# A two-layer graph convolution: the weight product of a tile cut in two, one part set inside the next tile's gather products, and ScalarE's normalisation put ahead of its copies

**Trace summary.** One profiled execution on the slowest core, in us unless ns is written; L12 is line 12 of the kernel. 1 busy time (PEld: TensorE's weight loads), 2 busy tenths in 40 slices (PEclk: granted clock), 3 DMA queues, 4 the chain that ended last, 5 costly groups with the idle time before them and its releaser, 6 DMA issues. The chain is left out here.

```text
span 1838.9 us, 52089 instructions
## 1 busy us (share of the span) xinstructions
PE 1381.2 (75%) x17518; PEld 955.6 (52%) x17519; DVE 805.8 (44%) x1275; ACT 939.0 (51%) x3075; POOL 1199.4 (65%) x1273
## 2 busy tenths in 40 slices
PE   5547888888888768888888888882667666666665
PEld 4324556565666445556666666551444444444444
DVE  7741121111112102222222222232888888888887
ACT  6622223322332233333433343332789988898895
POOL 5157667777777376666666666616777777777760
PEclk9988999999999989999999999995788888888888
DMA  8669999999999598998898898838999999999991
GB/s 267 234 216 323 340 328 330 330 334 337 332 330 340 177 328 304 326 322 318 312 331 322 313 328 320 315 133 289 316 357 351 350 349 349 346 349 354 349 337 59
DMA packets 136451, 567.57 MB, mean 309 GB/s; under 512 B 29943, under 2 KB 32079, under 8 KB 136393
## 3 DMA queue, kind: packets, MB, share of 16 engines
q0 software_dynamic: 96720, 479.66, 73.0%
q1 hardware_dynamic: 32563, 67.72, 10.6%
q10 hardware_dynamic: 7110, 19.43, 3.1%
HBM read 516.60 MB, written 50.12 MB: 308 GB/s over the span
## 5 line engine op out<-in xcount | busy, mean ns | idle before, releaser
L969 POOL DMA_INDIRECT ring_c<-table,slot_c x788 | 748.2, 950 | 350.1 <-issue 233.4
L1453 POOL DMA_INDIRECT ring<-table,slot_g x417 | 414.4, 994 | 130.6 <-issue 118.9
L1015 ACT ACTIVATE slot_c<-cidx 128x8 int32 (+1 forms) x104 | 21.3, 208 | 691.6 <-DMA ring_c<-table,slot_c 667.7
L1595 ACT ACTIVATE ring<-ring,weight x1152 | 279.1, 335 | 0.6
L1867 DVE TENSOR_TENSOR ring<-ring,ps_w 128x3120 f32 x72 | 242.7, 3399 | 4.2 <-ACT ps_w L1574 1.7
L1212 DVE TENSOR_TENSOR hots<-iota_w,cdl 128x192 f32<-128x192 bf16 (+1 forms) x204 | 71.6, 367 | 368.7 <-PE ps_sum1a L1174 120.2
L1157 PE MATMUL ps_yb<-weights,sum_tb 128*128 128x512 f32 (+1 forms) x576 | 206.4, 517 | 0.0
L1701 PE MATMUL ps_acc<-ring,hot_f 128*32 128x195 f32 x3136 | 160.3, 348 | 50.9 <-DVE ring L1867 46.7
L1157 PE MATMUL ps_ya<-weights,sum_ta 128*128 128x512 f32 (+1 forms) x576 | 193.8, 493 | 0.0
L1157 PEld LDWEIGHTS ps_yb<-weights,sum_tb 128*128 128x128 f32 x576 | 114.4, 203 | 86.1 <-issue 80.0
L1701 PEld LDWEIGHTS ps_acc<-ring,hot_f 128*32 128x32 f32 x3136 | 99.2, 115 | 112.3 <-DVE ring L1867 83.5
(11 more groups left out here) (380 smaller groups left out, 1754.9 us busy)
## 6 DMA issues: line engine op xcount, KB each, us to landing
ring_c<-table,slot_c POOLq DMA_INDIRECT x788
table<-weights SPq DMA_DIRECT2D x25, 396.0 KB, 7.5
table<-nodes SPq DMA_DIRECT2D x25, 384.0 KB, 3.9
table<-nodes ACTq DMA_DIRECT2D x25, 384.0 KB
turned_table<-weights SPq DMA_DIRECT2D x25, 384.0 KB
nodes<-in_x ACTq DMA_DIRECT2D x24, 384.0 KB
turned_g<-turned_table SPq DMA_DIRECT2D x24, 384.0 KB
out_x<-nodes SPq DMA_DIRECT2D x24, 384.0 KB
```

The source lines that it names most:

```text
L969: eng.indirect_dma_start(out=ring[:, k, :], out_offset=None, in_=table, in_offset=bass.IndirectOffsetOnAxis(ap=slot[t][:, at:at + 1], axis ...
L1015: eng.activation(slot[t][:, :], cidx[:, ds(q, 1), t * CS // 2:(t + 1) * CS // 2].rearrange("p a c -> p (a c)"), ACT.Copy).then_inc(slot_re ...
L1453: eng.indirect_dma_start(out=ring[:, b * RB + at * FROW:b * RB + (at + 1) * FROW], out_offset=None, in_=table3, in_offset=bass.IndirectOff ...
L1595: last = eng.activation(head, head, ACT.Copy, scale=weight[:, c, h:h + 1])
```

**Old kernel.**

- median of 3 runs: 1842.23 us (1838.16 to 1847.03)
- profiled execution: 1840.74 us, span 1838.9 us
- TensorE matmul busy: 1381.2 us (75%)
- GpSimd busy: 1199.4 us (65%)
- ScalarE / VectorE busy: 939.0 / 805.8 us
- DMA, mean over the span: 309 GB/s
- gathers of the convolutions: 788, 748.2 us busy, 350.1 us idle ahead of them

**Task.**

```python
def gcn_conv(x, edge_index, W, b, n_nodes):        # run twice, W1 then W2, relu between
    loop = jnp.arange(n_nodes)
    src, dst = concat(edge_index[0], loop), concat(edge_index[1], loop)
    deg = segment_sum(ones, dst)
    norm = rsqrt(deg)[src] * rsqrt(deg)[dst]
    msg = (x @ W.T)[src] * norm[:, None]
    return segment_sum(msg, dst) + b
...
h = relu(layernorm(x))                             # x: 3125 x 768 float32, 50000 edges sorted by dst
x = x + gcn_conv(relu(gcn_conv(h, W1, b1)), W2, b2)
h = relu(layernorm(x))
x = x + graph_attention(h, src, dst)               # 12 heads of 64
```

**Modification.**

`weigh` is split into `weigh_half`. `weigh_early` does the 512-column part of tile j-1 between the second and the third unit of tile j (in the last tile, which has two units, between the first and the second); the 256-column part stays where `weigh` was. On ScalarE, `norm` comes before `lay_own`; the first convolution has no `norm` there. No operation is added to the computation or taken from it.

```diff
@@ ScalarE, step(j, par)
                                 conv_quads(eng, j, follow)
-                                if not isinstance(j, int) or j + 1 < NT:
-                                    lay_own(j + 1, 1 - par)
                             if not first and has(j, 2):
                                 norm(j - 2)
+                            if has(j, 0) and (not isinstance(j, int) or j + 1 < NT):
+                                lay_own(j + 1, 1 - par)
                             if not first and has(j, 0) and (not isinstance(j, int) or j + 1 < NT):
                                 reload(j + 1)
@@ TensorE
-                        def weigh(jj):
+                        def weigh_half(jj, half):
+                            c0, n = HALVES[half]
+                            for k in range(KB):
+                                last = eng.matmul(ps_y[:, c0:c0 + n], turned(jj)[:, k, :], w[:, k, c0:c0 + n], start=(k == 0), stop=(k == KB - 1))
+                            return last
+
+                        def weigh_early(jj):
                             eng.wait_ge(s_w[layer], 80)
                             eng.wait_ge(s_tr, jj + 1)
+                            eng.wait_ge(s_b, jj + 1)
+                            eng.sem_inc(passed, 1)
+                            weigh_half(jj, 0)
+
+                        def weigh(jj):
                             if is_last(jj):
+                                eng.wait_ge(s_tr, jj + 1)
...
-                            eng.wait_ge(s_b, jj + 1)
-                            for c0, n in HALVES:
-                                for k in range(KB):
-                                    last = eng.matmul(ps_y[:, c0:c0 + n], turned(jj)[:, k, :], w[:, k, c0:c0 + n], start=(k == 0), stop=(k == KB - 1))
-                            last.then_inc(s_y, 1)
+                            weigh_half(jj, 1).then_inc(s_y, 1)
@@ TensorE, visit(q) in step(j, par)
                                     for s in range(units_of(j)):
+                                        if s == min(2, units_of(j) - 1) and has(j, 1):
+                                            weigh_early(j - 1)
                                         eng.wait_ge(hot_ready[s], q + 1)
```

**Effect.** The edit saved 1.6% of the run time.

The kernel became faster: 1811.96 us median of 3 runs (1810.83 to 1813.60) against 1842.23, a ratio of 0.9842 (95% interval 0.9808 to 0.9876), which is about 29 us. The forecast was 1820 us.

A forecast was written before the change was run, and what follows sets the result against it. GpSimd's gather issue was taken to bound the first convolution, its waits for TensorE to slow the second. The second's tiles would save 1.0 us each, 24 us in all, of which 22 was taken: 1820 us, range 1802 to 1839.

The forecast's parts named there:

- this block held back the places of the ring: Second convolution: features, turn and whole product delay the release of ring places; GpSimd waits 60.5 us, 3.5 a tile.
- turn's wait for ScalarE: Second convolution, TensorE: earlier landing of the last rows should shrink this wait for features_out, 32.1 us, 1.9 a tile.
- the ceiling: Second convolution: reaching only the first one's 334 GB/s makes a tile 22.2 us, 1.0 us less, 24 us in all.
- norm ahead of the own rows: ScalarE: putting norm before lay_own's 5.38 us alone does not shorten turn's wait, since features_out still follows both.
- The step that was wrong: the first convolution: First convolution: GpSimd issues 225 gathers in 280 us without pause, TensorE's order is hidden; nothing expected there.
- the strongest way to be wrong: Both convolutions: unit two's places free 5.9 us later; 0.5 us for each of 48 tiles, 1866 us; slower 0.09.

**Why the time fell to 1812 us, and where the prediction was right and wrong.**

**The main cause.** The kernel became 29 us faster because of the split of the weight product in the second convolution. With the split alone, ScalarE's order left as it was, the second convolution took 546.8 us instead of 600.1, 53 us less, and the kernel 1798.7 us. The other half of the change puts ScalarE's `norm` of a tile ahead of its copies of the tile's own rows into PSUM (`lay_own`); it takes 18 us of the gain back. The split in the first convolution can take some more.

**What the split does.** For each tile TensorE sums the gathered rows in four units, then does a block of its own: features (the product with the attention maps), turn (a transposition) and the weight product. The prediction said that this block held back the places of the ring into which GpSimd gathers, and that breaking it would let the last rows land before TensorE wants them, so that turn's wait for ScalarE shrinks. That is what happened. GpSimd's wait for TensorE fell from 3.6 us a tile to 2.1 with the change and to 1.0 with the split alone (60.5, 36.9 and 18.4 us between 720 and 1110 us). In most tiles ScalarE reaches its copies of the features 7.24 us after a tile's last gathered rows have landed, and TensorE's turn waits for these copies. Before, in seven of the 17 tiles between 720 and 1110 us, features began only 2.7 us after that landing, and TensorE then stood still for 3.6 us. One of these tiles before (the first row marks the landing):

```profile
933.71 0.21 ACT L1015 ACTIVATE slot_c<-cidx 128x8 int32 x1 [5.65 <-DMA ring_c<-table,slot_c]
...
936.40 1.62 PE L1130 MATMUL ps_fb<-weights 128*128 128x132 f32 x12
...
941.59 1.54 PE L1142 MATMUL ps_fb<-ident,weights 128*128 128x128 f32 x6 [3.58 <-ACT a L1066]
```

With the split alone, features begin 4.4 to 6.1 us after the landing, and turn waits at most 1.9 us. By tile, between 720 and 1110 us (gathers / 16 tiles; TensorE busy and the rest of the tile, in us):

| kernel | us a tile | TensorE busy | idle | granted clock |
|---|---|---|---|---|
| before | 390 / 16.81 = 23.20 | 20.26 | 2.94 | 0.96 |
| the change | 390 / 17.88 = 21.82 | 20.07 | 1.75 | 0.96 |
| split alone | 390 / 18.44 = 21.15 | 19.50 | 1.66 | 1.00 |
| norm ahead alone | 390 / 15.88 = 24.57 | 21.12 | 3.44 | 0.91 |
| split alone, one spare ScalarE copy a tile | 390 / 18.00 = 21.67 | 20.05 | 1.62 | 0.97 |

From before to the change, idle time fell by 1.2 us a tile: turn's wait from 1.91 to 1.34, the matmuls' waits for gathered rows from 0.99 to 0.31. From before to the split alone a tile became 2.05 us shorter, 1.28 of it idle time and 0.76 busy time at a higher clock. The shorter waits of GpSimd and of TensorE came together in these runs, and how much each of them gives was not separated. With only the 256-column part between the units the gain was smaller (584.5 us, against 565.3 with 512 columns and 618.4 with none, all with norm ahead). So the gain grows with the amount of TensorE's own work that stands ahead of the units whose rows come last.

**The step that was mis-sized: the ceiling.** The prediction capped the gain at 24 us, because the second convolution would only reach the 334 GB/s of the first. It reached 341 GB/s in the change and 351 with the split alone, where the gain was 53 us. The rate of another stage was no ceiling, since that stage was held by GpSimd's issue of 1.244 us a gather: of 68.6 us that GpSimd stood idle ahead of its gathers there, 66.1 were its own issuing. The Trainium skill, "DMA: Bandwidth & Descriptors", section "Specifications", states about 358 GB/s of HBM for one core. The trace agrees with that as the mean of a long stretch (351 GB/s in 390 us of the split alone), but single windows of 20 us reach 368 GB/s, so no run here shows it as a limit. By that page's figure an estimate of the tile is 23.2 x 320 / 358 = 20.7 us. The split alone took 21.15 us a tile.

**The step that was wrong: norm ahead of the own rows.** The prediction took this order on ScalarE for neutral, as the copies of the features still follow both operations. It costs 18 us, with the split (546.8 to 565.3) or without (600.1 to 618.4; that alone made the kernel 1.1% slower). The sum of the two operations was the same, but not what stands between them. The reload of x, a transfer that ScalarE issues just ahead of those copies, must wait for the own rows to be done; in the old order norm ran during that wait, in the new one nothing does, and the features are copied 8.1 to 8.3 us after the landing instead of 7.24. A delay added to the split alone, one spare copy of 0.75 us in that place, of which 0.65 us reached the copies of the features, cost 13.0 us in the second convolution. Where there is no split, norm also stands waiting for VectorE's statistics (13.1 us in 390), with the own rows behind it.

One part of this stays open. Norm ahead costs 18 us, the delay of 0.65 us a tile cost 13. Putting the reload behind ScalarE's other copies, in the change, took the delay away and gave only 2 us. But the later reload costs 12.7 us by itself where norm is not ahead; it then starts within 1.1 us of two stores of about the same size, which may be the reason and was not tested by itself. With the reload later the two orders differ by 3.4 us (562.9 and 559.5) instead of 18.5, as they should if norm's place costs through the reload, though one effect can mask the other there. How they share the last few microseconds was not separated.

**The clock as an amplifier.** A longer wait at turn costs more than itself. In the tile of the change where TensorE had waited 2.39 us, the granted clock then stood at 0.50 (1.2 GHz), and the 256-column product took 4.44 us; where it had waited 1.26 us, in the split alone, the clock stayed at 1.00 (2.4 GHz) and the product took 2.76. It did not follow every such wait: of seven waits of 1.96 to 2.61 us in the change between 720 and 1110 us, six were followed by the lower clock, and one of 2.50 us was not. The Trainium skill, "TensorE: Matmul & The Clock Gate", Part 1, describes these two levels and that idleness brings the lower one; the trace agrees in six of the seven, with 4.44 against 2.76 us in the tiles above.

From the change to the split alone TensorE's busy time a tile fell by 0.6 us, with the same work, and its idle time by 0.1. Nearly all of that is the 256-column product right behind turn. Its matmuls between 720 and 1110 us (busy us, mean ns), with the split alone, with the change, and with the spare copy:

```profile
L1148 PE MATMUL ps_yb<-weights,sum_tb 128*128 128x256 f32 x227 | 52.1, 379 | 0.0
```

```profile
L1148 PE MATMUL ps_yb<-weights,sum_tb 128*128 128x256 f32 x204 | 56.5, 436 | 0.0
```

```profile
L1151 PE MATMUL ps_yb<-weights,sum_tb 128*128 128x256 f32 x216 | 59.4, 433 | 0.0
```

Twelve matmuls a tile at 433 to 436 ns instead of 379 make about 0.7 us. So, with the split in place, norm's place and the spare copy cost their time mostly through a slower TensorE and hardly through more waiting (idle 1.75 and 1.62 us a tile, against 1.66).

**The step that was wrong: the first convolution.** The prediction expected nothing there, as GpSimd issues without a pause. It named the other case only as the strongest way to be wrong, with places that come free too late (it spoke of unit two; they are the third unit's). GpSimd has seven gathers (8.7 us) to do between the release of the first unit's places and its need of the third's, and with the 512-column part in between these come free after 2.4 + 5.4 + 2.4 = 10.2 us. That happened: GpSimd waited 22 us for TensorE between 280 and 560 us, in which 212 gathers were done instead of 225. With the 256-column part there instead (2.4 + 2.8 + 2.4 = 7.6 us) the waits were 2.7 us and 223 gathers were done. The net price is smaller than these 13 gathers (16 us), since the split gains some gathers in the first 160 us of that convolution: its end moved from 625 to 631 us (four executions without the split) to 626 to 640 us (five with the large part early). Timed, leaving the split out of the first convolution took the kernel with the split alone from 1798.7 to 1789.4 us (ratios to the kernel before 0.9777 and 0.9708), but changed nothing where norm was ahead (0.9849 against 0.9842). That it costs is shown in the one case; its size lies between nothing and 13 us.

**The sum.** 53.3 us from the split in the second convolution, less 18.5 for norm's place, less 10.4 in the first convolution of the profiled execution, and 2.7 from the untouched rest, make 27.1 us between the two profiled spans. The forecast of 1820 us came close by luck in its size: a gain set too small and two costs set at zero nearly cancelled.

**What to carry to other kernels.**

Read what a wait at the end of a chain is measured from. Here it was, in most tiles, the landing of the last rows plus a fixed 7.24 us on ScalarE, so the cure was to place independent TensorE work ahead of the units that need those rows, as much as the gatherer's free places allow, and not to reorder ScalarE. Before swapping two operations of an engine because their sum stays the same, look for an instruction behind them that waits for the last one: what ran during that wait was free. And a rate that another stage reaches is a ceiling only if that stage is held by the same resource.

**What was not expected of the hardware.**

Delays well below a microsecond on ScalarE cost the kernel most of their length: 0.65 us a tile, 16.3 us in all, cost 13.0 us. They did so through TensorE's clock: with the delay TensorE's idle time a tile stayed as it was (1.62 and 1.66 us), but the 256-column product behind turn took 433 ns a matmul on average instead of 379, and 4.43 us instead of 2.76 in a tile where the wait had grown to 2.95 us. And the place of a 384 KB reload mattered as much: issued between two stores, within 1.13 us, it cost 12.7 us over the second convolution, with the same bytes to move.
